# A bound on the loads in line at the start of a graph layer on eight cores

**Trace summary.** The page is one execution under the profiler, slowest core; times in us unless marked ns, Lnnn a source line. Parts: engine busy times, 40 slices in busy tenths (PEclk is TensorE's granted clock), DMA queues, the critical chain, the costliest instruction groups (busy, mean ns, idle before and its releaser), DMA issues.

```text
span 227.4 us, 2508 instructions; the slowest of 8 cores (224.9 to 227.4 us)
## 1 busy us (share of the span) xinstructions
PE 154.0 (68%) x688; PEld 72.6 (32%) x688; DVE 154.0 (68%) x335; ACT 80.8 (36%) x145; POOL 36.8 (16%) x23
## 2 busy tenths in 40 slices
PE   0006999998999899899699959999967940000000
PEld 0002444443444344344244424444426830000000
DVE  0267986693677778478487658995578765886654
ACT  0064752750545265053132505415022000007782
POOL 1003422203032031212303301151200000000000
PEclk9999999999999999999999999999997995555555
DMA  5999999999999999999999999999999999899992
GB/s 148 266 321 340 327 329 336 337 324 334 333 339 343 330 344 343 336 331 350 320 341 310 301 327 354 327 340 339 327 346 334 343 333 339 294 277 313 337 383 101
DMA packets 12175, 72.77 MB, mean 320 GB/s; under 512 B 1281, under 2 KB 2434, under 8 KB 4354
## 3 DMA queue, kind: packets, MB, share of 16 engines
q1 hardware_dynamic: 12016, 72.36, 95.5%
q10 hardware_dynamic: 146, 0.26, 0.6%
HBM read 71.57 MB, written 1.05 MB: 319 GB/s over the span
## 4 chain that ended last, share of the span: by engine, by line
DMA 79%; DVE 10%; issue 9%; SPq 1%; DVEq 0%
DMA adj_ring<-rows 51%; DMA adj_ring<-cols 22%; DMA h_parts<-cols 6%; DVE flags L433 3%; DVE mask L418 2%; DVE newt L403 1%; DVE stats L385 1%; DVE veps L395 1%; SPq L253 0%; DVE mv L392 0%; DVE flags L540 0%; DVE rstd L408 0%; DVE newt L406 0%; DVE flags L530 0%; DVE x_own L463 0%
## 5 line engine op out<-in xcount | busy, mean ns | idle before, releaser
L570 PE MATMUL ps_z<-mask,h_parts 128*128 128x512 fp8e5 x512 | 117.0, 382 | 1.6 <-POOL h_parts L293 1.6
L570 PEld LDWEIGHTS ps_z<-mask,h_parts 128*128 128x128 f16 x512 | 50.2, 98 | 64.1 <-issue 5.1
L418 DVE TENSOR_SCALAR mask<-adj_ring 128x2048 uint8<-128x2048 f32 x32 | 48.2, 1506 | 29.1 <-DMA adj_ring<-rows 29.1
L433 DVE TENSOR_SCALAR_CACHE_REDUCE flags<-adj_ring 128x2048 uint8<-128x2048 f32 (+1 forms) x24 | 48.2, 2019 | 14.1 <-DMA adj_ring<-cols 13.9
L293 POOL TENSOR_TENSOR h_parts<-h_full,h_parts 128x1024 f16<-128x1024 f32 x16 | 36.1, 2254 | 122.8 <-ACT h_parts L322 122.8
L559 PE MATMUL ps_count<-mask,ones 128*128 128x512 fp8e5 x128 | 33.7, 386 | 25.6 <-DVE mask L418 25.6
L311 ACT ACTIVATE h_full<-x_ring,shift,rstd 128x256 f32<-128x256 f32 x56 | 29.1, 590 | 40.9 <-DVE shift L411 40.9
L360 ACT ACTIVATE own_flags<-mask 128x1024 bf16<-128x1024 fp8e5 (+1 forms) x13 | 13.6, 1047 | 36.5 <-DVE mask L474 34.9
L559 PEld LDWEIGHTS ps_count<-mask,ones 128*128 128x128 f16 x128 | 12.2, 98 | 41.9 <-issue 28.4
L385 DVE BATCH_NORM_STATS2 stats<-x_ring 128x6 f32<-128x256 f32 x56 | 19.6, 414 | 0.0
L322 ACT ACTIVATE h_parts<-h_full 128x1024 f16<-128x1024 f32 x16 | 16.9, 1057 | 1.9
(11 more groups left out here) (32 smaller groups left out, 49.3 us busy)
## 6 DMA issues: line engine op xcount, KB each, us to landing
adj_ring<-rows SPq DMA_DIRECT2D x32, 1024.0 KB, 24.5
adj_ring<-cols SPq DMA_DIRECT2D x21, 1024.0 KB, 20.0
x_ring<-x SPq DMA_DIRECT2D x7, 1024.0 KB, 26.4
adj_ring<-cols SPq DMA_DIRECT2D x7, 512.0 KB, 8.2
h_parts<-cols SPq DMA_DIRECT2D x5, 512.0 KB, 7.4
x_own<-x SPq DMA_DIRECT2D x1, 1024.0 KB, 8.7
out<-x_own SPq DMA_DIRECT2D x1, 768.0 KB, 5.2
h_parts<-cols SPq DMA_DIRECT2D x1, 448.0 KB, 6.9
```

Source lines behind the costliest of these rows:

```text
L418: nc.vector.tensor_scalar(mask[:, g:g + ROW_GROUPS, :].rearrange("p g r -> p (g r)"), adj_ring[:, n % SLOTS, 0:ROW_GROUPS * R], 0.0, float ...
L433: last = nc.vector.tensor_scalar(flags[:, n % 2, at:at + length], adj_ring[:, k % SLOTS, at:at + length], 0.0, None, ALU.not_equal, ALU.ad ...
L570: last = nc.tensor.matmul(ps_z[fh][ih][:, :], h_part[:, h_slot(g), fh * P:(fh + 1) * P], moving(g, ih), start=(g == 0 and h_part is h_hi), ...
```

**Old kernel.**

| what | before |
|---|---|
| median of 3 runs | 227.11 us (226.86 to 227.68) |
| the profiled execution's own time | 228.48 us |
| its span on the slowest core, core 4 | 227.4 us (all cores 224.9 to 227.4) |
| busy: TensorE, VectorE, ScalarE, GpSimd | 68%, 68%, 36%, 16% |
| bytes moved, mean rate | 72.77 MB, 320 GB/s |
| share of the chain that ended last: DMA | 79% |
| issue of the first, second and third load of SyncE | 1.06, 1.49, 1.96 us |
| issue of the seventh and eighth (col 0, x 2) | 5.12, 5.68 us |

**Reference program.**

```python
def gnn(h, adj, W, b):
    A = (adj != 0).astype(h.dtype)       # 8192 x 8192
    hidden = h @ W + b                   # 8192 x 256
    deg = jnp.sum(A, axis=0)             # counts down each column
    return A @ hidden / deg[:, None]

h = jnp.maximum(layernorm(x), 0.0)       # x: 8192 x 256, float32
x = x + gnn(h, adj, W, b)
```

**Change tried.** Among the first eight loads of SyncE's order, the third to the eighth each wait, ahead of their issue, until the load two places before has landed. The order of the loads, their sizes and their buffers stay as they were, and so does everything from the ninth load on.

```diff
+BEGIN_LOADS = 8
+BEGIN_IN_FLIGHT = 2
...
+        def landed(load):
+            return x_pair_loaded(load[1]) if load[0] == "x" else adj_loaded(adj_index[load])
+
...
         def sync_program(sp):
 
             n = 0
-            for load in order:
+            for m, load in enumerate(order):
+                if BEGIN_IN_FLIGHT <= m < BEGIN_LOADS:
+
+                    sp.wait_ge(*landed(order[m - BEGIN_IN_FLIGHT]))
                 if load[0] == "x":
                     pair = load[1]
                     if pair > X_SLOTS:
```

**Effect.** Slower: a run takes 0.98% more time than it did.

| | before | after |
|---|---|---|
| median | 227.01 us (226.86 to 228.08, 6 runs) | 229.62 us (229.0 to 231.06, 6 runs) |
| the profiled execution's own time | 228.48 us | 229.87 us |
| its span on the slowest core, core 4 | 227.4 us | 228.8 us |
| spans of all cores | 224.9 to 227.4 us | 226.4 to 228.8 us |

The ratio is 1.0098, 95% interval 1.0072 to 1.0124: the kernel is slower by 1.0%, 2.2 us, or 2.6 us by the medians. The interval of the ratio, 1.6 to 2.8 us, holds both figures.

The account below looks back on a forecast made before the run. The prediction took the kernel to be bounded by its loads, with DMA engines 0.99 busy at 334 GB/s. Six waits losing 0.1 to 0.2 us each, 0.9 us in all, gave 227.1 + 0.9 = 228.0 us, range 226.5 to 230.2.

Parts of the forecast that it names:

- DMA engines running apart: At the six waits: if skew between DMA engines costs 0.5 us at each, the kernel takes 230 us.
- That lost transfer moves the end: At the start: time the DMA engines lose is not won back later and moves the end by as much.
- The start and completion of a load: A lone 768 KB store takes 5.2 us, 2.4 us of it transfer; some 2.8 us are start and completion.
- 0.1 to 0.2 us lost at each wait: At six early waits: new loads come just in time for the slowest DMA engine, others briefly run dry; 0.9 us in all.
- The support drawn from the end of the kernel: Late in the kernel five 512 KB loads in line landed at full rate, so two of 1,024 KB are nearly enough.
- The way to the other side: From 5 to 7.5 us: if the issue burst causes the low rate, the change wins back 1.1 us, ending at 226.3 us.

**Why the prediction was right about the direction and too low in size.**

It forecast 228.0 us in a range of 226.5 to 230.2, most likely within 0.5% or slower by more, at nearly equal chances. The measured 229.62 us lie in the range and on the slower side, to which it gave 0.44. The direction and the kind of cost were right and the size was not: 0.9 us forecast, 2.2 to 2.6 measured. The prediction also said what it would be if DMA engines running apart cost 0.5 us at each wait, 230 us, and the measured time lies nearer to that than to its forecast.

**The main cause.** With two loads of 1 MB in line, each load takes about 3.5 us where the stream needs 3.14 us, and the kernel is bounded by its loads. Six such loads cost 2.1 us, and 2.2 us (2.6 by the medians) were measured. Fourteen waits instead of six cost 4.8 us, 0.34 us for each. With three in line, at five waits, the loss was gone (ratio to the kernel before 0.9990, 0.9981 to 1.0000). The depth of the line is therefore shown to be the cause, not the waits as such. The order of the loads was the same in all of them, and TensorE's first matmul started at 17.4 us against 17.2 before, averaged over the cores, too little for 2 us.

**That lost transfer moves the end: right.** The prediction said that time lost by the DMA engines at the start is not won back. With one load in line the loss by spacing was 7 x 2.05 = 14.4 us on the slowest core and 7 x 1.9 = 13.3 us on average, and the kernel took 15.1 us more in its single run. With the change itself the deficit at 40 us was 2.7 us, and the medians differ by 2.6 us. The profiled pair differs by only 1.4 us, because the profiled execution before was itself 1.5 us above its median.

**The start and completion of a load: right in kind, 2.8 us forecast, 1.9 measured.** It was taken from a lone store. With a single load in line, loads stood 5.03 us apart on average over the cores and 5.19 on the slowest, of which 3.14 are transfer: 1.9 and 2.05 us. The Trainium skill, page "DMA: Bandwidth & Descriptors", section "Anatomy of one DMA — SWDGE (gpsimd) path", gives a fixed cost of some 2.0 us per DMA for that path. These loads are issued by SyncE, and the 1.9 and 2.05 us agree with its figure.

**The step that failed: 0.1 to 0.2 us lost at each wait.** It measured 0.34 to 0.35 us. The prediction reckoned with the slowest DMA engine, which still has a whole load of 3.1 us before it at a landing, and let the others count for part of a microsecond at most. What had been moved by then says otherwise. On core 4 after the change, the window from the start to the issue of the third load:

```profile
0.00:10.31 10.31, 0.00 (x0) 0.00 (x0) 0.00 (x0) 0.00 (x0) 0.76 (x7) 1.00 0.75 191
```

10.31 us at 191 GB/s = 1.97 MB had been moved, out of 2.36 MB (two loads and the 0.26 MB of w, the weights). So 0.39 MB was left, 1.2 us at the full rate, and not 3.1 us. Averaged over the cores it was 0.52 MB or 1.6 us at this issue and 0.69 MB or 2.1 us at that of the eighth load. That is about as long as the 1.9 us for starting and completing, so nothing is in reserve. In the third microsecond behind the issue of the third load the DMA engines were 0.76 busy on average over the cores, and on core 4 their share stays at 0.84 to 0.96 from 12.5 to 27.5 us.

Two things can make so few bytes be left: the time from the last byte of a load to its report, and DMA engines that run apart. The first alone would cost nothing at two in line, as the 1.9 us of starting and completing fit into the 3.14 us of the load behind. So by these sums either engines that are ahead of the slowest stand dry, which is what the prediction weighed, or a load takes longer to start while another is moving. The trace has no row for each DMA engine, and no run separates the two. That depth costs is shown, and this mechanism is argued. The same page, section "Why a DMA increments its semaphore by 16 and not by 1", says that up to 16 DMA engines finish independently and the full count means that all data has landed. By that rule a wait for a landing is a wait for the slowest, and the 1.97 MB fit it without proving it.

**The support drawn from the end of the kernel: wrong.** Late in the kernel five loads of 512 KB in line, 2.6 MB, ran at the full rate, and from that two of 1,024 KB were called nearly enough. What counts by the runs is what stands behind the load that lands: there four loads, 2.1 MB, here one, 1.05 MB. With three in line it is 2.1 MB as well, and that cost nothing.

**The way to the other side: fell.** The slow stretch from 5 to 7.5 us was put down, as a rival, to the burst of eight issues, which gave 226.3 us, a time just outside the stated range. With two loads issued the slow stretch was still there, 180 GB/s against 169.

**What stays open.** A single wait costs more than a sixth of the whole: 1.6 us when only the eighth load waits, behind a line of seven, and 0.7 us when only the third load waits. The bytes left do not explain the difference: 0.55 MB and 0.53 MB, and with the change 0.52 to 0.69 MB. Right behind the issue the late wait lost 0.9 us and the early one 0.7 us. The rest of the late wait's cost is a lower rate from 30 to 40 us, 316 GB/s at a DMA share of 1.00, where the line is full again. With the change it is 319, and with the early wait 343. With the loads after the change held to three in line it was 324, and the early wait has a burst of issues behind it too, so the burst is not the cause. The cause of the lower rate was not found.

**What to carry to other kernels.**

In a stream that bounds a kernel, a bound on the loads in line must leave, behind the load whose landing is waited for, clearly more transfer than one load's start and completion. Here the latter was 1.9 us: 1 MB behind (3.1 us) cost 10% of the rate and 2 MB (6.3 us) cost nothing. Only loads of 1 MB were tried. Under a steady bound the loss is for each load, so read it from the spacing of the issues against bytes over rate, and multiply. A single wait behind a long line cost more than that sum gives. A time to landing that gets shorter is no gain if the issue moved later by as much.

**What the hardware showed that was not expected.**

- When a load is reported as landed, much of the next has been moved already. On average over the cores only 0.52 MB of the 1.05 MB behind it was left at the third issue after the change, and 0.55 MB behind a line of seven. How this divides into DMA engines that end apart and the time of the report is not shown.
- A rate of 316 to 319 GB/s at a DMA share of 0.99 to 1.00, for 10 us after a line had run low at 25 to 28 us, where 333 to 343 GB/s is usual. The busy share alone did not show that loss.
- The kernel before took 227.0 us with the result and 224.6 and 224.7 us on the chips of the experiments, 1% apart, as much as the change itself.
